# Edge stage of a graph kernel: placing and output maps split over the units of a four, index loads released by landed rows

## What was changed

In the rounds of fours, TensorE places half of the sums (four of eight blocks) in each of the first two units and makes half of the output maps (two of four) in each of the last two. The maps go to bank 7 in place of bank 6, for every group, so the first half of a placing (bank 6) no longer waits for the maps' copy; the second half does. ScalarE's copies follow: the placed sums are copied in the second unit, the maps at the start of the next four. GpSimd adds a window's stage in the second unit of a round, three rounds behind, in place of the fourth unit, two rounds behind. In the rounds of pairs the order of the work is as it was. SyncE's index load of unit k waits for the landed rows of unit k - 4 in place of that unit's first product.

```diff
--- before.py
+++ after.py
@@ -511,7 +511,7 @@
             with sp.Fori(1, NG // D_SLOTS) as i:
                 for s in range(D_SLOTS):
                     k = i * D_SLOTS + s
-                    sp.wait_ge(dm.prod, k * TJ + 1)
+                    sp.wait_ge(dm.rows_in[s], i * 16 * TJ)
                     idx_d(s, k)
                     sp.wait_ge(dm.prod, k * TJ + TJ)
                     hidden_d(s, k)
@@ -714,8 +714,10 @@
                     add_leftover(dx, out, stage_xd, 7, X_INDEX_D)
                 if known and k == ADD_LAG:
                     pool.wait_ge(dx.added, 16)
-                if r is not None and s == 3 and not (known and k < 2 * D_SLOTS):
-                    add_window(dm, out, o_sb, k - 2 * D_SLOTS - 3, r, i - 2, first=known and k == 2 * D_SLOTS + 3)
+                if r is not None and s == 1 and not (known and k < 3 * D_SLOTS):
+                    add_window(dm, out, o_sb, k - 3 * D_SLOTS - 1, 1 - r, i - 3, first=known and k == 3 * D_SLOTS + 1)
+                if known and k == (FOURS + 1) * D_SLOTS + 3:
+                    add_window(dm, out, o_sb, k - 2 * D_SLOTS - 3, 1, FOURS - 1)
                 if r is None and s % 2 == 1:
                     add_window(dm, out, o_sb, k - ADD_LAG, s // 2, group(i - 2, s, False))
 
@@ -948,9 +950,9 @@
 
             def copy_maps(to):
 
-                nc.scalar.activation(to[:, 0:MUL], psum[:, 6, 0:MUL], ACT.Copy)
+                nc.scalar.activation(to[:, 0:MUL], psum[:, 7, 0:MUL], ACT.Copy)
                 return nc.scalar.activation(to[:, MUL:4 * MUL].rearrange("p (v m) -> p m v", m=3),
-                                            psum[:, 6, MUL:4 * MUL].rearrange("p (m v) -> p m v", m=3), ACT.Copy)
+                                            psum[:, 7, MUL:4 * MUL].rearrange("p (m v) -> p m v", m=3), ACT.Copy)
 
             def copy_sums(x_, w, units_done):
 
@@ -994,13 +996,15 @@
                         matches(k + 1, (s + 1) % 2)
                     if first:
                         continue
+                    if s == 0 and four_behind and not (isinstance(i, int) and i == 1):
+                        copy_o(dm, i - 2, r)
                     if opens(s, four):
-                        w = group(i, 0, False) if s else group(i - 1, 3, four_behind)
-                        copy_sums(dm, w, k)
-                        copy_T(dm, w)
-                    elif s == 1 or not four:
-                        w = group(i, 0, False) if s == 3 else group(i - 1, 3, four_behind)
-                        copy_o(dm, w, 0 if s == 3 else 1 - r if four_behind else 1)
+                        copy_sums(dm, group(i, 0, False) if s else group(i - 1, 3, four_behind), k)
+                    if s == 1 if four else s % 2 == 0:
+                        copy_T(dm, group(i, 0, False) if s == 2 else group(i - 1, 3, four_behind))
+                    if s % 2 == 1 and not four:
+                        copy_o(dm, group(i, 0, False) if s == 3 else group(i - 1, 3, four_behind),
+                               0 if s == 3 else 1 - r if four_behind else 1)
 
             matches(0, 0)
             more_leftovers(act, dl, dl_turn, leftover_d)
@@ -1540,12 +1544,12 @@
                                                sum_sb[:, c * P:(c + 1) * P], ident[:, :])
                 last.then_inc(x_.pe, 1)
 
-            def maps():
-
-                for m in range(4):
+            def maps(ms=range(4)):
+
+                for m in ms:
                     for c in range(2):
                         at = ((0, 7), (4, 1), (5, 2), (6, 3))[m][c]
-                        last = nc.tensor.matmul(psum[:, 6, m * MUL:(m + 1) * MUL],
+                        last = nc.tensor.matmul(psum[:, 7, m * MUL:(m + 1) * MUL],
                                                 sumT_sb[:, at * P:(at + 1) * P],
                                                 wout_sb[:, 2 * min(m, 1) + c, :], start=(c == 0), stop=(c == 1))
                 return last
@@ -1597,20 +1601,26 @@
                         if m == 2:
                             done.then_inc(x_.tile[a], 1)
 
-            def place_sums(x_, w, s2):
-
-                pe.wait_ge(x_.x_copied, w + 2)
-                pe.wait_ge(x_.y_copied, w + 2)
-                pe.wait_ge(x_.staged, w + x_.bufs)
-                pe.wait_ge(x_.place, w + 1)
-                for c in range(8):
-                    last = nc.tensor.matmul(psum[:, 6 + c // 4, (c % 4) * P:(c % 4 + 1) * P],
+            def place_half(w, s2, half):
+
+                if half == 0:
+                    pe.wait_ge(dm.x_copied, w + 2)
+                    pe.wait_ge(dm.place, w + 1)
+                else:
+                    pe.wait_ge(dm.y_copied, w + 2)
+                    pe.wait_ge(dm.staged, w + dm.bufs)
+                for c in range(4 * half, 4 * half + 4):
+                    last = nc.tensor.matmul(psum[:, 6 + half, (c % 4) * P:(c % 4 + 1) * P],
                                             sum_sb[:, c * P:(c + 1) * P], place[:, s2, :], start=True, stop=True)
-                last.then_inc(x_.T, 1)
-
-            def output_maps(x_, w):
-                pe.wait_ge(x_.T_copied, w + 2)
-                maps().then_inc(x_.o, 1)
+                if half:
+                    last.then_inc(dm.T, 1)
+
+            def maps_half(w, half):
+                if half == 0:
+                    pe.wait_ge(dm.T_copied, w + 2)
+                last = maps(range(2 * half, 2 * half + 2))
+                if half:
+                    last.then_inc(dm.o, 1)
 
             def d_step(i, s, r=0, four=False, four_behind=False, known=None):
 
@@ -1625,12 +1635,18 @@
                 if known == D_SLOTS:
                     pe.wait_ge(dx.act, 7)
                 if known is None or known >= D_SLOTS:
-                    if opens(s, four):
-                        w0 = group(i, s - 2, False) if s else group(i - 1, 3, four_behind)
-                        place_sums(dm, w0, (1 - r if four_behind else 1) if s == 0 else 0)
-                    if s == 1 or s == 3 and not four:
-                        w0 = group(i, 0, False) if s == 3 else group(i - 1, 3, four_behind)
-                        output_maps(dm, w0)
+                    if four:
+                        if s < 2:
+                            place_half(i - 1, 1 - r, s)
+                        else:
+                            maps_half(i - 1, s - 2)
+                    else:
+                        w0 = group(i, 0, False) if s >= 2 else group(i - 1, 3, four_behind)
+                        for half in range(2):
+                            if s % 2 == 0:
+                                place_half(w0, 0 if s else 1 - r if four_behind else 1, half)
+                            else:
+                                maps_half(w0, half)
                 sum_sides(dm, s, k, w, first=opens(s, four), final=closes(s, four))
 
             more_leftovers(pe, dl, dl_turn, leftover_d)
@@ -1654,8 +1670,10 @@
                     d_step(i, s)
             for s in range(D_SLOTS):
                 d_step(NT - 1, s, known=NG - D_SLOTS + s)
-            place_sums(dm, GROUPS - 1, 1)
-            output_maps(dm, GROUPS - 1)
+            for half in range(2):
+                place_half(GROUPS - 1, 1, half)
+            for half in range(2):
+                maps_half(GROUPS - 1, half)
 
 
 def kernel(x, src, dst, edge_attr_4, edge_attr_8, L0_gnn_W_self, L0_gnn_b_self, L0_gnn_W_neigh, L0_gnn_gamma,
```

## The program it belongs to

```python
x0, x1 = _lin_irreps(x0, x1, W_up0, W_up1)            # per node, before the edge stage
for W in (W_mlp1, W_mlp2, W_mlp3):
    h = SILU_2MOM * jax.nn.silu(h @ W / jnp.sqrt(jnp.float32(W.shape[0])))
tpw = h @ W_mlp4 / jnp.sqrt(jnp.float32(W_mlp4.shape[0]))
w1, w2, w3, w4 = jnp.split(tpw, 4, axis=-1)           # weights of each edge
s0 = x0[sender]; s1 = x1[sender]                      # gathered rows
y0 = edge_attrs[:, 0:1]; y1 = edge_attrs[:, 1:4]
p1 = w1 * s0 * y0
p2 = (w2 * s0)[:, :, None] * y1[:, None, :]
p3 = w3[:, :, None] * s1 * y0[:, None, :]
p4 = w4 * jnp.einsum('eum,em->eu', s1, y1) / SQRT3
m0 = jnp.concatenate([p1, p4], axis=-1)
m1 = jnp.concatenate([p2, p3], axis=1)
msg0 = jax.ops.segment_sum(m0, receiver, num_segments=num_nodes)
msg1 = jax.ops.segment_sum(m1, receiver, num_segments=num_nodes)
o0, o1 = _lin_irreps(msg0, msg1, W_out0, W_out1)      # the output maps
out = jnp.concatenate([o0, o1.reshape(num_nodes, 3 * MUL)], axis=-1)
```

## Where the time went without the edit

| | before |
|---|---|
| median time of 3 runs | 2693.29 us (2687.66 to 2697.77) |
| time of the profiled execution | 2678.02 us |
| its span | 2676.5 us, 60756 instructions |
| PE busy | 2391.6 us (89%) |
| DVE busy | 1760.3 us (66%) |
| ACT busy | 1263.4 us (47%) |
| POOL busy | 1755.6 us (66%) |
| edge stage of the second layer | about 1495 us to the end of the span |
| of it, rounds of fours | to about 2010 us |

### Its profile

One profiled execution on the slowest core, in us unless ns is written; L12 is line 12 of the kernel. 1 busy time (PEld: TensorE's weight loads), 2 busy tenths in 40 slices (PEclk: granted clock), 3 DMA queues, 4 the chain that ended last, 5 costly groups with the idle time before them and its releaser, 6 DMA issues.

```text
span 2676.5 us, 60756 instructions
## 1 busy us (share of the span) xinstructions
PE 2391.6 (89%) x16503; PEld 1234.3 (46%) x16503; DVE 1760.3 (66%) x3888; ACT 1263.4 (47%) x3788; POOL 1755.6 (66%) x1808
## 2 busy tenths in 40 slices
PE   7897888788888777788887999999999999999998
PEld 3443344334443333344366444444445555555554
DVE  5652001123344566778880899999999999999996
ACT  3443555555555555566554333333334444444443
POOL 1034777777777777777711667777777777777773
PEclk9997889988888888888898999999999999999999
DMA  8876888888899999999975777778787787787885
GB/s 254 220 246 201 242 239 244 247 258 261 258 261 257 267 276 276 282 290 280 284 218 180 202 214 212 215 215 217 211 217 213 210 214 212 210 215 210 212 213 112
DMA packets 327047, 619.92 MB, mean 232 GB/s; under 512 B 99239, under 2 KB 154121, under 8 KB 326793
## 3 DMA queue, kind: packets, MB, share of 16 engines
q0 software_dynamic: 149600, 453.73, 61.6%
q1 hardware_dynamic: 110757, 123.41, 15.1%
q10 hardware_dynamic: 66640, 42.18, 5.1%
HBM read 486.62 MB, written 132.51 MB: 231 GB/s over the span
## 4 chain that ended last, share of the span: by engine, by line
PE 45%; DMA 13%; issue 13%; POOL 12%; DVE 11%; POOLq 2%; ACT 2%; DVEq 1%; SPq 1%; ACTq 0%
PE psum L1574 11%; PE psum L1595 7%; PE psum L1548 6%; PE psum L1585 6%; PE psum L1607 6%; POOL rows_alone L630 5%; POOL work L630 5%; DMA rows_alone<-table,src_idx 4%; DVE big L1297 3%; PE psum L1426 3%; PE psum L1406 2%; PE psum L1440 2%; DMA work<-table,src_idx 2%; DMA src_idx<-in_src_g 2%; DVE big L1294 2%
## 5 line engine op out<-in xcount | busy, mean ns | idle before, releaser
L630 POOL DMA_INDIRECT work<-table,src_idx x784 | 775.4, 989 | 293.2 <-issue 218.8
L630 POOL DMA_INDIRECT rows_alone<-table,src_idx x784 | 770.1, 982 | 280.6 <-issue 222.3
L1574 PE MATMUL psum<-late,big 64*128 64x512 f32 x1568 | 447.1, 625 | 4.8 <-DVE big L1297 2.0
L1440 PE MATMUL psum<-net 128*128 128x256 f32 (+1 forms) x1176 | 367.5, 435 | 9.8 <-ACT net L823 7.6
L1297 DVE TENSOR_TENSOR big<-psum,rows_alone 128x768 f32<-128x768 f32 x392 | 372.3, 950 | 0.0
L1297 DVE TENSOR_TENSOR big<-psum,work 128x768 f32<-128x768 f32 x392 | 371.4, 948 | 0.0
L1232 DVE TENSOR_SCALAR deg<-late 128x1 f32<-128x1 f32 x49 | 7.5, 154 | 495.4 <-DMA late<-acc 491.8
L823 ACT ACTIVATE net<-psum 128x256 f32<-128x256 f32 x588 | 194.9, 380 | 241.1 <-PE psum L1440 235.5
L1595 PE MATMUL psum<-big 128*32 128x256 f32 x4704 | 289.7, 379 | 0.0
L1406 PE MATMUL psum<-rows_alone,pick 128*32 128x512 f32 x784 | 133.7, 761 | 150.4 <-DMA rows_alone<-table,src_idx 145.1
L1440 PEld LDWEIGHTS psum<-net 128*128 128x128 f32 (+1 forms) x1176 | 201.4, 198 | 131.5 <-issue 115.2
(11 more groups left out here) (198 smaller groups left out, 3158.6 us busy)
## 6 DMA issues: line engine op xcount, KB each, us to landing
hidden<-net ACTq DMA_DIRECT2D x98, 256.0 KB, 4.4
big<-hidden SPq DMA_DIRECT2D x196, 128.0 KB
acc<-work POOLq DMA_DIRECT2D x76, 256.5 KB
out<-big POOLq DMA_DIRECT2D x76, 256.0 KB
acc<-late SPq DMA_DIRECT2D x50, 256.5 KB, 4.1
out<-late SPq DMA_DIRECT2D x50, 256.0 KB, 6.3
late<-acc SPq DMA_DIRECT2D x49, 256.5 KB, 5.8
work<-in_x SPq DMA_DIRECT2D x49, 256.0 KB, 3.0
```

What stands on the lines that cost most here:

```text
L630: nc.gpsimd.indirect_dma_start(rows[s][:, j * D:(j + 1) * D], None, table, bass.IndirectOffsetOnAxis(ap=src_idx[s][:, j:j + 1], axis=0)).t ...
L1440: nc.tensor.matmul(psum[:, 5 + n, 0:HALF], w, h, start=True, stop=True).then_inc(net_layer[n], 1)
L1574: nc.tensor.matmul(psum[:, 2 * i2 + a, :], h3_in[part, s, i2 * P:(i2 + 1) * P], w4_sb[part, :], start=True, stop=True).then_inc(x_.weights, 1)
```

## Timing with the edit

New time over old: 0.9873, so faster.

| | before | with the change |
|---|---|---|
| median time | 2690.47 us of 4 runs | 2655.23 us of 4 runs (2649.17 to 2663.27) |
| ratio to before | | 0.9873, 95% interval 0.983 to 0.9915 |
| time of the profiled execution | 2678.02 us | 2663.27 us |
| its span | 2676.5 us | 2661.7 us |
| a four, mean of 20 rounds | 23.25 us | 21.74 us |

The account below looks back on a forecast made before the run. TensorE bounds the pairs, unchanged; in fours VectorE (21.7 us) should set the pace, with GpSimd's about 22 us close. Taking 22.0 us a four saves 1.36 us, 29 us over 21 rounds: 2665 us, range 2651 to 2681.

Parts of the forecast that it names:

- In the pairs TensorE is the bound and nothing changes there: Rounds of pairs: two units take 12.38 us, all of it TensorE busy; the change leaves that order alone, so no gain counted.
- In a four VectorE's own need is 21.7 us, and it waits for TensorE where the unit has a whole block: Fours: VectorE needs 5.38 us a unit plus about 0.2 us for the place tile; 1.32 us idle, waiting for sums.
- With halves a TensorE unit costs about 5.2 us: Fours after the split: every TensorE unit about 5.2 us, under VectorE's 5.38 us, so VectorE should set the pace.
- GpSimd needs about 22 us a four and so holds it there: Fours, next limit: 16 gathers at 0.95 + 0.30 us, about 0.3 us between units, add 1.03 us and a gap.
- A four takes 23.36 us before: Length of a four before the change, read from the profile, from which the forecast 22.0 us was subtracted.
- The saving of 1.36 us a round: Fours: 22.0 us expected after the change, 1.36 us less each, 29 us over 21 rounds.
- the forecast of 2665 us: Predicted kernel time with the change, range 2651 to 2681 us, chance 0.86 for faster.
- The earlier index loads only take away some of GpSimd's waits: SyncE's earlier index loads in the fours: they only remove some of GpSimd's waits for indices; no separate size given.
- ScalarE has room for the moved copies: Fours: ScalarE, busy 8.23 us of 23.36, can take the moved copies.
- the rival that the halves would wait for its copies: Halves wait for ScalarE's copies in four units, not two: four near 23.2 us, time about 2690 us; within 0.5% had 0.12.

## Afterwards

### Why the prediction was right, and the term that was off

Before the change a four took 23.25 us on the mean of 20 rounds, after it 21.74 us. VectorE's selections had waited about 1.3 us in every four, nearly all of it for TensorE's sums (0.53 and 0.79 us in one four, which cost 1.50 us because a wait also ends the 0.09 us by which two records of VectorE overlap); after the change VectorE waited for nothing from 1588 to 1945 us. That is the main cause of the measured gain: halves of the placing and of the maps in every unit, in place of whole blocks in two of four. A TensorE unit with a whole block takes 6.19 us and VectorE's 5.38 us; with a half it needs 5.29 us, as was seen with VectorE's selections cut to a quarter. Over the 21 rounds from the first place tile (the 128x128 tile that VectorE makes once a four) to the last one of the fours this is 31.5 us, of the 32.3 us by which the profiled edge stage got shorter; the ratio of the times is 0.9873 (0.983 to 0.9915), or 34 us.

Point by point:

- *In the pairs TensorE is the bound and nothing changes there.* Right: two units took 12.38 us before and after, TensorE busy throughout. A busy row alone doesn't show a bound, but with VectorE's selections cut to a quarter two units took 12.38 us too, so VectorE did not hold the pairs.
- *In a four VectorE's own need is 21.7 us, and it waits for TensorE where the unit has a whole block.* Right, to 0.04 us. With the placing whole in one unit and the maps whole in another, not adjacent, and all else as changed, VectorE waited 0.33 and 0.53 us behind the two blocks and the four took 22.83 us. So bank 7, the later copies and adds and the distance of the blocks together gave 0.42 us of the 1.5 us, and cutting the blocks in halves gave 1.09 us.
- *With halves a TensorE unit costs about 5.2 us.* Off by 0.09 us: 5.29 us. A half block took 1.08 to 1.09 us from its start to the next work and a whole one 1.99 us, so the four halves cost about 0.35 us more a four than the two blocks. The forecast had taken a block at its record of 2.05 us, which overlaps the next one, and so a unit without a block at 4.14 us; it takes 6.19 - 1.99 = 4.20 us. A unit with a half was still under VectorE's 5.38 us, but the room is 0.09 us a unit and not 0.2.
- *GpSimd needs about 22 us a four and so holds it there.* This step failed; it is the term that was mis-sized. The sum had taken 0.3 us of idle time between units, on top of the 0.30 us ahead of every gather, for GpSimd's own cost. It was waiting, and it went away as soon as the rest of the kernel was faster: with the old index loads and the split alone the four took 21.74 us, and with VectorE's selections cut to a quarter it took 21.18 us, GpSimd keeping up both times. In the latter it ran without a pause, so its own need is about 21.2 us: fourteen gathers of 1.25 us, two behind the add at 1.33 and 1.29 us from start to start, and the add, which puts 1.03 us more between two gathers. The term was 0.8 us too high for GpSimd, and it had cost the forecast 0.26 us a four, about 5 us.
- *A four takes 23.36 us before.* The stretch of 1809.05 to 1832.41 us was taken a little too long (TensorE's next placing starts at 1832.34 us), and the fours alternate between 23.18 and 23.29 us with a mean of 23.25 us. The saving of 1.36 us a round was forecast from one term too high by 0.11 us and one too high by 0.26 us, which in part cancel; it was 1.50 us. That is 3 of the 10 us by which the median of 2655.23 us lies under the forecast of 2665 us. Another 3 us are the median before, which was 2693.29 us when the forecast was made and 2690.47 us beside the result. Under 1 us lies behind the fours, and the last 3 us or so stay open; they are well within the interval of the ratio, which spans 23 to 46 us of saving.
- *The earlier index loads only take away some of GpSimd's waits.* Right: alone they gave a ratio of 0.9997 (0.9982 to 1.0013) and left the four at 23.25 us, and the split without them gave 0.9885 (0.9858 to 0.9912). Between 0.9885 and 0.9873 the intervals leave no room for a verdict, but the four is 21.74 us in both.
- *ScalarE has room for the moved copies.* Right: it was busy 8.32 us of 21.74, and from 1588 to 1945 us no other engine waited for it, so the rival that the halves would wait for its copies falls too.

The Trainium skill ("Perfetto Trace Analysis", section "Optimization Strategy") says that the most-contended engine can change between regimes and that interleaving the regimes can help in addition to work within each; for the engine that one works on it advises finding the gaps and what ends them. The trace agrees on a scale of microseconds: TensorE's units of 6.19 us and VectorE's of 5.38 us took turns at the limit within one four, and evening them out was worth 1.50 us of 23.25.

### What to carry to other kernels

Where two engines pass units to each other through two buffers, the time of a round can be well above the larger of their sums. With the two blocks in adjacent units it was close to the sum of the larger one of each unit (2 x 6.19 + 2 x 5.38 + 0.2 = 23.3 us, measured 23.25), though TensorE needed only 20.8 us (2 x 6.19 + 2 x 4.20) and VectorE 21.7. With the same blocks in units that are not adjacent it was 22.83 us, less than that sum, as part of a long unit was made up in the bare one behind it. Only cutting the blocks until every unit fits under the other engine's unit brought the whole 1.5 us; moving them apart without cutting gave less than a third of it. Size an engine that isn't the limit from records in which it ran without a pause; idle time beyond the gap that is always there (0.30 us ahead of each gather here) was waiting, even where the profile named no releaser. To see which of two full engines sets the pace, shorten the work of one and see whether the round follows.

### What the runs showed of the hardware that was not expected

- A wait of TensorE or GpSimd can lie within a busy record. In the changed fours TensorE is shown busy 21.74 us of 21.74, as VectorE is, and the chain of waits from 1800 to 1850 us gives TensorE all of it:

```profile
by line: PE psum L1578 40.4%; PE psum L1599 23.3%; PE psum L1589 17.9%; PE psum L1552 10.9%; PE psum L1613 8.7%
```

With VectorE's selections cut to a quarter the same TensorE work took 21.18 us, again shown as busy throughout. The Trainium skill ("Perfetto Trace Analysis", section "Identifying the Most-Contended Engine") says that the busy share of matmuls is no good measure of how close one is to the roofline; these two stretches agree, as both show TensorE full and one of them holds 0.56 us a four of waiting. In the same way the gather of 1.32 us held a wait for VectorE; the gathers without one took 0.95 us (up to 1.04 us right behind an add), and with VectorE's selections cut to a quarter the gathers that VectorE releases took 0.95 us too.
- Cutting a run of 16 matmul records in two costs time: 1.08 to 1.09 us for a half against 1.99 us for the whole, about 0.17 us for each cut. What the time goes into isn't shown; a cut adds one more change between kinds of matmul.
- The first place tile of the edge stage moved by up to 17.5 us between profiled executions, nearly all of it (16.1 us between the farthest two) in code ahead of the stage that is the same (1500.05 us before, 1504.08 with the index loads alone, 1506.38 with the split alone, 1517.56 with both). Why isn't shown. What a change inside a stage does is better read from the mean period of that stage, which came out within 0.01 us (23.25 us before and again with the index loads alone; 21.74 us with the split alone and again with both), than from the difference of two spans.
